# A fused attention and ternary feed-forward layer: the first pass goes tile by tile, and the weight pieces are shared out anew

**Profiler page.** The page is one execution under the profiler, slowest core; times in us unless marked ns, Lnnn a source line. Parts: engine busy times, 40 slices in busy tenths (PEclk is TensorE's granted clock), DMA queues, the critical chain, the costliest instruction groups (busy, mean ns, idle before and its releaser), DMA issues.

```text
span 3175.8 us, 42658 instructions; the slowest of 8 cores (3155.7 to 3175.8 us)
## 1 busy us (share of the span) xinstructions
PE 2758.3 (87%) x15684; PEld 1477.1 (47%) x15960; DVE 1352.4 (43%) x2370; ACT 916.7 (29%) x1446; POOL 66.7 (2%) x108
## 2 busy tenths in 40 slices
PE   0466658787788998899999999999999899989999
PEld 0344436565677444444444444444444344434444
DVE  1355457676778333433333334444444350051000
ACT  1345447676777455312221221000000000000000
POOL 0011110000000000000000000000000000000000
PEclk9888879898999999999999999999999999999999
DMA  6322165656554788545544543344334274474442
GB/s 141 120 107 107 54 140 142 135 127 138 136 122 112 252 306 298 208 166 179 179 177 166 178 153 110 126 139 139 136 126 139 90 256 146 137 247 140 131 128 85
DMA packets 107212, 485.60 MB, mean 153 GB/s; under 512 B 10096, under 2 KB 33280, under 8 KB 73344
## 3 DMA queue, kind: packets, MB, share of 16 engines
q1 hardware_dynamic: 65904, 332.88, 31.2%
q10 hardware_dynamic: 35456, 102.77, 9.2%
q0 software_dynamic: 5648, 47.20, 8.4%
HBM read 473.38 MB, written 56.62 MB: 167 GB/s over the span
## 4 chain that ended last, share of the span: by engine, by line
PE 69%; DMA 14%; DVE 6%; issue 5%; ACT 5%; ACTq 0%; DVEq 0%; SPq 0%
PE PS L674 38%; PE PS L686 17%; DMA arena<-ffn_w 10%; DMA arena<-h 3%; PE PS L573 3%; PE PS L635 2%; PE PS L498 2%; PE PS L586 2%; PE PS L598 2%; PE PS L516 1%; DVE bst L1019 1%; PE PS L491 1%; ACT arena L919 1%; ACT arena L896 1%; DVE arena L1188 1%
## 5 line engine op out<-in xcount | busy, mean ns | idle before, releaser
L674 PE MATMUL PS<-arena 128*128 128x512 bf16 x5519 | 1211.1, 379 | 10.9 <-DVE arena L1284 5.0
L674 PEld LDWEIGHTS PS<-arena 128*128 128x128 bf16 x5632 | 551.3, 98 | 670.0 <-issue 6.8
L686 PE MATMUL PS<-arena 128*128 128x512 bf16 x2760 | 610.2, 381 | 33.9 <-DVE arena L1344 20.3
L686 PEld LDWEIGHTS PS<-arena 128*128 128x128 bf16 x2816 | 276.1, 98 | 368.0 <-issue 38.6
L1321 DVE TENSOR_TENSOR arena<-arena,PS 128x1024 bf16<-128x1024 f32 x88 | 107.5, 1222 | 714.1 <-PE PS L674 714.1
L953 ACT ACTIVATE arena<-PS 128x1024 f32<-128x1024 f32 x88 | 90.1, 1024 | 1028.4 <-PE PS L674 1028.4
L1284 DVE SCALAR_TENSOR_TENSOR arena<-arena,thr 128x2048 bf16<-128x2048 f32 (+1 forms) x154 | 315.3, 2047 | 16.4 <-DVE arena L1280 0.5
L573 PE MATMUL PS<-arena 128*128 128x256 bf16 x2048 | 253.0, 278 | 0.2 <-issue 0.2
L1188 DVE CUSTOM_DVE_ANT_0 arena<-PS,arena,sinkb 128x640 f32<-128x640 f32 x256 | 238.7, 937 | 0.3 <-issue 0.3
L860 ACT ACTIVATE arena<-arena,negm 128x641 bf16<-128x641 f32 x256 | 211.6, 830 | 56.1 <-DVE negm L1188 55.3
L573 PEld LDWEIGHTS PS<-arena 128*128 128x128 bf16 x2048 | 205.0, 100 | 42.3 <-issue 3.5
(11 more groups left out here) (96 smaller groups left out, 1760.5 us busy)
## 6 DMA issues: line engine op xcount, KB each, us to landing
arena<-ffn_w SPq DMA_DIRECT2D x206, 1024.0 KB, 6.3
arena<-ffn_w SPq DMA_DIRECT2D x116, 512.0 KB, 5.4
arena<-hid_mid ACTq DMA_DIRECT2D x32, 1408.0 KB, 7.3
arena<-h SPq DMA_DIRECT2D x36, 1024.0 KB, 7.1
arena<-out_w POOLq DMA_DIRECT2D x32, 1024.0 KB, 9.8
hid_mid<-arena ACTq DMA_DIRECT2D x88, 256.0 KB, 4.1
x_mid<-arena ACTq DMA_DIRECT2D x16, 1024.0 KB, 6.9
arena<-x_mid SPq DMA_DIRECT2D x32, 512.0 KB, 6.1
```

Source lines behind the costliest of these rows:

```text
L674: m = e.matmul(K.PS[:, pc:pc + 512], K.bf(wq + kc * 128, 128), K.bf(F_LN2T + kc * RT + hf * 1024 + nn * 512, 512), start=(kc == 0), stop=( ...
L686: return e.matmul(K.PS[:, i * 512:(i + 1) * 512], K.bf(F_LN2T + c // 11 * F_PIECE + c % 11 * 512 + i // 2 * 128, 128), K.bf(w3_slot(g // 4 ...
```

**Old kernel.**

| | before |
|---|---|
| median time, us | 3182.95 |
| profiled execution: its own time, us | 3177.33 |
| its span on the slowest core (core 2), us | 3175.8 |
| spans of the eight cores, us | 3155.7 to 3175.8 |
| PE busy | 87% |
| VectorE (DVE) busy | 43% |
| ScalarE (ACT) busy | 29% |
| granted TensorE clock, mean of the core, share of full speed | 0.955 |

**Reference program.**

```python
# x: (2, 8192, 2048); 16 heads of 128, one key and value head, window 512
x = x + attn(layernorm(x)); x = x + ffn(layernorm(x))

def attn(h):
    q = h @ wq_comp @ wq_up                  # 2048 -> 512 -> 16 * 128
    q = rmsnorm(rope(q)) * q_norm_w          # rope on the first 64 of 128
    k = rmsnorm(rope(h @ wk)) * k_norm_w
    v = h @ wv
    p = softmax(concat([masked(q @ k.T * scale), sink]))
    y = (p[..., :t] @ v) @ out_w1 (in 4 groups) @ out_w2
    return y

def ffn(x):                                  # 2048 -> 5632 -> 2048
    def bitlinear(x, w):
        gamma = mean(abs(w))
        return x @ clip(round(w / gamma), -1, 1).T
    return bitlinear(sigmoid(bitlinear(x, w1)) * bitlinear(x, w2), w3)
```

**Patch.** The first pass becomes one loop over steps. In step t TensorE transposes hidden tile t+1, multiplies tile t by the compressed-query, key and value weights with the tile's rows as the stationary operand (512 columns into one bank, 256 into another; the first four tiles need no queries), transposes the normed queries of tile t-8 (t-8 and its successors count from the first tile that has queries) and makes the full queries of the next. Compressed queries now come out with rows on the partitions, so they are copied to SBUF and transposed (`c_transposes`), which is new. ScalarE empties each tile's products by itself (four activations, `product_evict`) instead of four tiles at once, and the sum of squares of a key comes from that activation. VectorE scales a tile before it takes the moments of the next. G1 goes from 16 to 20 pieces and G2 from 36 to 32, so attention takes 64 half pieces, one with every second pair, where 72 were spread as nine to sixteen pairs. The weights of the three products are one tensor, loaded in four parts.

```diff
-G1, G2, G3 = 16, 36, 36
+G1, G2, G3 = 20, 32, 36
 GCOL1, GCOL = 2 * NW - G1, G1 + 2 * G2 + G3
 
 
+
+
+LEAD = 4
+QSTEP = 4 + LEAD
+
+
 def pt_units():
 
     order = []
-    for u in range(4):
-        order += [("x", u, 0), ("x", u, 1)]
-    for u in range(4, 8):
-        order += [("x", u, 0), ("x", u, 1)]
-        if u == 5:
-            order.append(("k", 0, 0))
-    for j in range(NT):
-        if j:
-            order += [("q", j - 1, 0), ("q", j - 1, 1)]
-        if j % 4 == 0:
-            order.append(("k", j // 4 + 1, 0))
-        if j + 8 < NSRC:
-            order += [("x", j + 8, 0), ("x", j + 8, 1)]
-    order += [("q", NT - 1, 0), ("q", NT - 1, 1)]
+    for t in range(-1, NT + QSTEP):
+        if t + 1 < NSRC:
+            order += [("x", t + 1, 0), ("x", t + 1, 1)]
+        if 0 <= t - QSTEP < NT:
+            order += [("q", t - QSTEP, 0), ("q", t - QSTEP, 1)]
+        if 4 <= t < NSRC:
+            order.append(("c", t, 0))
+        if t >= 5 and t % 4 == 1 and (t - 5) // 4 < NCH:
+            order.append(("k", (t - 5) // 4, 0))
     return {key: n for n, key in enumerate(order)}
...
-    for u in range(2, 11):
+    for u in range(2, NSRC):
         hidden_in(u)
-    weight_in(0)
-    weight_in(1)
-    for j in range(NT):
-        if j + 11 < NSRC:
-            hidden_in(j + 11)
-        if j + 2 < G1:
-            weight_in(j + 2)
+        if u >= 7:
+            weight_in(u - 7)
+    for n in range(NSRC - 7, G1):
+        weight_in(n)
...
-        if n in (5, 10, 14):
-            mask_in(n // 5 + 1 if n < 14 else 4)
+        if n in (5, 9, 13):
+            mask_in((n - 1) // 4 + 1)
...
+    def c_transposes(u):
+        e.wait_ge(K.s_c1, u - 3)
+        b = open_unit(("c", u, 0))
+        for c in range(4):
+            t = e.transpose(K.bank16(b)[:, c * 128:(c + 1) * 128],
+                            K.bf(O_Q1 + u % 2 * 512 + c * 128, 128),
+                            K.iden[:])
+        t.then_inc(K.s_pt, 1)
...
-    def block(b):
-
-        e.wait_ge(K.s_ptev, PTI["x", 4 * b + 3, 1] + 1)
-        for i in range(2 if b == 0 else 6):
-            n = kv_unit(b, i)
-            if n >= 2:
-                e.wait_ge(K.s_kvev, n - 1)
-            if n == 0:
-                e.wait_ge(K.d_wkv, 16)
-            if n == 4:
-                e.wait_ge(K.d_wqc, 16)
-            if i < 2:
-                for t in range(4):
-                    for kc in range(NKC):
-                        m = e.matmul(
-                            K.bank(2 + n % 2, t * 128, 128),
-                            K.bf(O_LNT + kc * 512 + t * 128, 128),
-                            K.bf((O_WV if i else O_WK) + kc * 128, 128),
-                            start=(kc == 0), stop=(kc == NKC - 1))
-            else:
-                for kc in range(NKC):
-                    m = e.matmul(
-                        K.bank(2 + n % 2),
-                        K.bf(O_WQC + kc * 512 + (i - 2) * 128, 128),
-                        K.bf(O_LNT + kc * 512, 512),
-                        start=(kc == 0), stop=(kc == NKC - 1))
-            m.then_inc(K.s_kv, 1)
+    def q_transposes(j, hb):
+        e.wait_ge(K.s_qrot, 2 * j + hb + 1)
+        e.wait_ge(K.s_qev, 2 * j + hb + 1)
+        b = open_unit(("q", j, hb))
+        for c in range(8):
+            t = e.transpose(K.bank16(b)[:, c * 128:(c + 1) * 128],
+                            K.bf(O_QR + hb * 1024 + c * 128, 128),
+                            K.iden[:])
+        t.then_inc(K.s_pt, 1)
+
+    def product_in(u):
+
+        e.wait_ge(K.s_ptev, PTI["x", u, 1] + 1)
+        if u:
+            e.wait_ge(K.s_kvev, u)
+        for kc in range(NKC):
+            if u == 0 and kc % 4 == 0:
+                e.wait_ge(K.d_w[kc // 4], 16)
+            x = K.bf(O_LNT + u % 2 * 2048 + kc * 128, 128)
+            if u >= 4:
+                e.matmul(K.bank(2), x, K.bf(O_W + kc * 768, 512),
+                         start=(kc == 0), stop=(kc == NKC - 1))
+            m = e.matmul(K.bank(3, 0, 256), x,
+                         K.bf(O_W + kc * 768 + 512, 256),
+                         start=(kc == 0), stop=(kc == NKC - 1))
+        m.then_inc(K.s_kv, 1)
 
...
-    for u in range(4):
-        x_transposes(u)
-    block(0)
-    for u in range(4, 8):
-        x_transposes(u)
-        if u == 5:
-            k_transposes(0)
-    block(1)
-    for j in range(NT):
-        queries(j, 0)
-        queries(j, 1)
-        if j:
-            q_transposes(j - 1)
-        if j % 4 == 0:
-            k_transposes(j // 4 + 1)
-        if j + 8 < NSRC:
-            x_transposes(j + 8)
-        if j % 4 == 3 and j < NT - 1:
-            block(j // 4 + 2)
-    q_transposes(NT - 1)
+    for t in range(-1, NT + QSTEP):
+        j = t - QSTEP
+        if t + 1 < NSRC:
+            x_transposes(t + 1)
+        if 0 <= t < NSRC:
+            product_in(t)
+        for hf in range(2):
+            if 0 <= j:
+                q_transposes(j, hf)
+            if 0 <= j + 1 < NT:
+                queries(j + 1, hf)
+        if 4 <= t < NSRC:
+            c_transposes(t)
+        if t >= 5 and t % 4 == 1 and (t - 5) // 4 < NCH:
+            k_transposes((t - 5) // 4)
...
+    def product_evict(u):
+
+        b, c = u // 4, u // 4 % 2 * 4 + u % 4
+        e.wait_ge(K.s_kv, u + 1)
+        if u >= 4:
+            if u >= 6:
+                e.wait_ge(K.s_pt, PTI["c", u - 2, 0] + 1)
+            e.activation(out=K.bf(O_Q1 + u % 2 * 512, 512), in_=K.bank(2),
+                         func=AF.Copy).then_inc(K.s_c1, 1)
+        e.activation(out=K.bf(O_V + u * 128, 128),
+                     in_=K.bank(3, 128, 128), func=AF.Copy)
+        if b >= 2:
+            e.wait_ge(K.s_kn, b - 1)
+        e.activation(out=K.f32(O_KRAW + c * 256, 128),
+                     in_=K.bank(3, 0, 128), func=AF.Copy)
+        if u:
+            e.wait_ge(K.s_kvev, u)
+        e.activation(out=K.f32(O_KSQ, 128), in_=K.bank(3, 0, 128),
+                     func=AF.Square, accum_out=K.krs[:, c:c + 1]
                      ).then_inc(K.s_kvev, 1)
...
-        if n:
-            e.wait_ge(K.s_red, n)
-        e.activation(out=K.f32(O_SQ, 1024)
+        if n >= 2:
+            e.wait_ge(K.s_red, n - 1)
+        e.activation(out=K.f32(O_SQ + hf * 2048, 1024)
...
-    for u in range(4):
-        x_evict(u)
-        x_deviation(u + 2)
-        normalise(u + 2)
-    block(0)
-    for u in range(4, 8):
-        x_evict(u)
-        x_deviation(u + 2)
-        normalise(u + 2)
-        if u == 5:
-            k_evict(0)
-    block(1)
-    for j in range(NT):
-        if j + 10 < NSRC:
-            x_deviation(j + 10)
-        q_squares(j, 0)
-        q_squares(j, 1)
-        if j:
-            q_evict(j - 1)
-        if j % 4 == 0:
-            k_evict(j // 4 + 1)
-        if j + 8 < NSRC:
-            x_evict(j + 8)
-            if j + 10 < NSRC:
-                normalise(j + 10)
-        if j % 4 == 3 and j < NT - 1:
-            block(j // 4 + 2)
-    q_evict(NT - 1)
+    for t in range(-1, NT + QSTEP):
+        j = t - QSTEP
+        if t + 1 < NSRC:
+            x_evict(t + 1)
+        if 0 <= j:
+            q_squares(j, 0)
+            q_squares(j, 1)
+        if 0 <= t < NSRC:
+            product_evict(t)
+        if t + 3 < NSRC:
+            normalise(t + 3)
+        if 0 <= j:
+            q_evict(j)
+        if 4 <= t < NSRC:
+            c_evict(t)
+        if t >= 4 and t % 4 == 0 and t // 4 <= NCH:
+            k_deviation(t // 4 - 1)
+        if t >= 5 and t % 4 == 1 and (t - 5) // 4 < NCH:
+            k_evict((t - 5) // 4)
+        if t + 4 < NSRC:
+            x_deviation(t + 4)
...
-        if m < NPAIR and m * 9 // 16 != (m + 1) * 9 // 16:
-            n = m * 9 // 16
+        if m % 2 == 0 and m // 2 < 2 * G2:
+            n = m // 2
...
     x_moments(0)
-    for u in range(6):
-        x_moments(u + 1)
-        x_scale(u)
-    k_rope(0)
-    k_sums(0)
-    k_scale(0)
-    for u in range(6, 10):
-        x_moments(u + 1)
-        x_scale(u)
-    k_rope(1)
-    for j in range(NT):
-        if j % 4 == 0:
-            k_sums(j // 4 + 1)
-        q_rope(j, 0)
-        if j % 4 == 0:
-            k_scale(j // 4 + 1)
-        q_rope(j, 1)
-        q_sums(j, 0)
-        q_sums(j, 1)
-        if j + 10 < NSRC:
-            x_scale(j + 10)
-            if j + 11 < NSRC:
-                x_moments(j + 11)
-        magnitude(j)
-        if j % 4 == 3 and j < NT - 1:
-            k_rope(j // 4 + 2)
+    x_moments(1)
+    x_scale(0)
+    x_moments(2)
+    x_scale(1)
+    for t in range(-1, NT + QSTEP):
+        j = t - QSTEP
+        if 0 <= j:
+            q_rope(j, 0)
+        if t + 3 < NSRC:
+            x_scale(t + 3)
+        if 0 <= j:
+            q_rope(j, 1)
+            q_sums(j, 0)
+            q_sums(j, 1)
+        if t + 4 < NSRC:
+            x_moments(t + 4)
+        if t >= 4 and t % 4 == 0 and t // 4 <= NCH:
+            k_rope(t // 4 - 1)
+            k_scale(t // 4 - 1)
+        if 0 <= t - 4 < G1:
+            magnitude(t - 4)
```

(163 more changed lines are left out.)

**After the run.** Faster: a run takes 6.5% less time than it did.

The new kernel took 2982.26 us (median; 2968.03 us at the fastest) where the kernel before took 3183.39: a ratio of 0.9355 with a 95% interval of 0.931 to 0.9399, about 200 us less. One of the four runs of each kernel (3085.78 and 3238.64 us) fell in a slower state and isn't in the ratio.

A forecast was written before the change was run, and what follows sets the result against it. The prediction took waiting, with no engine full, to bound the first pass, and waits for weight pieces to cost attention time. Savings of 55 and 25, less 10, plus 55 in attention made 125: 3183 - 125 = 3058 us, range 3005 to 3115.

The forecast's parts named there:

- the opening: First eight tiles of the first pass: scaling this tile before the next one's moments ends serial arrival, saving 25 us.
- a longer drain and four more pieces: First pass: the longer drain and four more magnitude pieces give about 10 us back.
- the part of the first pass that makes queries: First-pass steps: overlapping chains of different tiles save about 3.5 us a step, 55 us for 16 tiles.
- attention: Attention stage: 64 pieces at every second pair remove 16 unhidden refills of an estimated 3.5 us, 55 us in sum.
- TensorE's work was to stay near 13 us a tile: First pass: TensorE (PE) work per tile stays near 13 us, with 15 to 16 us expected a step.
- The feared chain: First pass: single product bank and strict ScalarE order chain each step to 24 us; with slow attention refills, about 3240 us.

**Why the prediction was right in direction and too small.**

The kernel became about 200 us faster, and the forecast was 125 (3058 us, 3005 to 3115). The gains that it named were all there, and each came out larger: 36 us instead of 25 in the opening, 89 instead of 45 (55, less 10 for a longer drain and four more pieces) in the part of the first pass that makes queries, 71 instead of 55 in attention. What it left out is that TensorE's busy time would itself fall.

**The main cause: the product fills TensorE's wait for the other engines.** In the old order TensorE waited in each tile while ropes, squares and evictions ran, and the other engines had little to do while it made the products of four tiles in a block. In the new order a tile's product runs in that time. With nothing changed but a wait that holds each product back until the ropes are done, the part of the first pass from the first queries to attention took 271.9 us instead of 187.6, and the kernel before 276.7. So without that one overlap 84 of the 89 us that this part gained are gone again, though products and evictions still go tile by tile.

**The step that failed: TensorE's work was to stay near 13 us a tile; it fell to 11.1.** The forecast took the 13 us from the old trace, put 2 to 3 us of waiting on top and so had 15 to 16 us for a step; it took 12.56. Those 13 us (52.17 for four tiles) were measured at a granted clock of 0.82, that is, with a part of the stretch at the lower of the clock's two levels, 1.2 and 2.4 GHz. In the new kernel the same products and sixteen transposes more take 44.44 us for four tiles, at a clock of 1.00, and the waiting is 1.4 us a step. The busy time of an engine that waits a lot held a second price of the waits, and the forecast had put this price at nothing. Over the whole part TensorE was busy for 181.6 us before and for 155.6 after, at a clock of 0.81 and 0.96, and idle for 95.1 and 32.0: of the 89 us, 63 are less waiting and 26 less busy time, where the forecast had 45 and none. So 26 of the 44 us that it missed here are busy time, and the other 18 are waiting that it had expected to stay. (It also spread its gain over 16 tiles, though only twelve steps hold both a product and queries.) The longer drain that it charged doesn't show: from the end of the last product to the first scores it is 40.6 us, where it was 45.7; the four pieces weren't tried alone.

That the waits lower the clock was tried. With the product held back, each of the twelve products took 6.5 to 8.1 us. With the wait filled by matmuls whose result nobody uses, nine of them took 5.2 us, at the full clock, and the stage became 17 us shorter for all the extra work.

**The opening: 25 us forecast, 36 measured.** The reason was right: with the old order of moments and scaling put back in the opening, the first queries started 23.7 us later. The remaining 12 us were not in the forecast and not tried alone; by the traces some 9 of them come after the ninth tile's moments, where the kernel before makes the products of four tiles in one block ahead of the first queries and the new one makes one tile's. The second tile landed some 16 us earlier (28.9 us instead of 44.9), where the weights come in four smaller loads, but little of that lasted: the third was only 6 us ahead (50.5 instead of 56.7).

**Attention: 55 us forecast, 71 measured.** The waits themselves were priced well. In the old trace the sixteen waits one pair behind another piece add up to 58 us of the 102 (forecast: 16 times 3.5, that is 56), and in the new one 51.9 us of waits are left, 50 less. With 64 pieces put back in the old spacing the waits rose to 104.1 us and attention to 603.6 us from 528.4, so the spacing, far more than the number of pieces, made the difference. The forecast again left out TensorE's busy time, which fell from 469.5 to 454.5 us; with the old spacing put back it rose to 477.4, at a clock of 0.89 instead of 0.95. In the old trace the pair behind a wait of 6.05 us took 6.2 us instead of 3.7, at a granted clock of 0.53. No run filled a wait in attention, so there the clock's part is read from traces. And the 16 us above the forecast are less than the 23 us by which attention differs among the eight cores of the new kernel (508.0 to 531.0). The Trainium skill says in "TensorE: Matmul & The Clock Gate", section "HAM oscillation — how this bites in real kernels", that when waits for loads stand between stretches of matmuls, TensorE's clock falls back, and each stretch begins at the lower rate. The trace agrees for that wait (3.21 us against 1.91 for the same sixteen products).

**The feared chain did not form.** The forecast named a chain of product, evictions, normalisation, query evictions and next transposes, 24 us a step, as the way to a slower kernel. The nearest thing to it is the kernel with the product held back, where the step was 19.7 us (78.64 for four). In the order as it was written, the ropes and squares of the queries and the evictions of the next tile's transposes run while the product does (ScalarE is busy for 4.24 us of a product of 5.19), the product's own evictions run beside the query work on TensorE, and the step took 12.56 us.

**The two stages may not be quite independent.** With the attention part of the change taken back, the kernel was about 117 us faster than before by the ratio (105 to 128), which agrees with the 125 that the trace of the full change shows for its first pass. But attention took 610.7 to 622.1 us on the eight cores of that run, where the same pieces in the same places took 590.7 to 601.0 in the kernel before. This rests on one trace of each, and what lengthened it was not tried.

**What to carry to other kernels.**

When an order of work is changed so that an engine waits less, don't take TensorE's busy time over from the old trace unless its granted clock there was near 1.00: scale the work to the full clock first, then add waits. Where a single buffer is loaded again after each use, space the uses evenly; here a piece one pair behind another waited 3.6 us in the mean, one at two pairs' distance 0.8. And before an order is called tight, look for the long independent piece of work (here a 5 us product) that can stand exactly where the engine waits for another engine's answer.

**What the runs showed of the hardware that was not expected.**

- Useless work made a kernel faster: with sixteen matmuls in each of twelve waits, nine of the twelve products behind them took 5.2 us (6.5 to 8.1 without), one of them at a granted clock of 1.00 where two without had 0.80 and 0.67, and the first pass became 17 us shorter. Where 4.4 to 4.8 us of waiting stayed open behind the filler, the product still took 6.6 to 7.9 us.
- The same attention program with 64 evenly spaced pieces took 506.6, 507.3, 528.4 and 540.9 us on core 2 in four kernels that differ only in the first pass, with 35.9, 35.5, 51.9 and 60.4 us of waits for pieces. Among the eight cores of one run it differs as much (509.6 to 548.6 us in the one with the product held back), and why was not tried. Differences of 20 us in the whole time had therefore to be read by stage.
